# Expert blocks behind a 128-token block: gates first, down weights split last, up products in two passes

**Trace summary.** How to read it: one execution, slowest core, us unless ns; L and a number is a source line. 1 busy time by engine, 2 the same in 40 slices (tenths; PEclk the granted TensorE clock), 3 DMA queues, 4 the chain that set the end, 5 groups by cost and what they waited for, 6 DMA issues and landing times.

```text
span 1467.9 us, 37041 instructions
## 1 busy us (share of the span) xinstructions
PE 1386.1 (94%) x14160; PEld 1116.7 (76%) x14160; DVE 1082.8 (74%) x2122; ACT 844.8 (58%) x1437; POOL 402.6 (27%) x469
## 2 busy tenths in 40 slices
PE   6788889999999998999999999999999999999998
PEld 1222147777777776999999999989899898988886
DVE  3577768999999895675437777777787787766666
ACT  3788867777778775322225666666666665622221
POOL 6600064444444431022111211111111110044443
PEclk8999999999999999999999999999999999999999
DMA  9999952322322121311115778677787777454466
GB/s 332 389 394 422 410 141 59 82 66 65 78 73 65 58 74 61 112 63 43 43 30 190 240 263 277 225 259 257 255 261 250 260 252 241 157 172 136 138 221 235
DMA packets 77904, 269.53 MB, mean 184 GB/s; under 512 B 9696, under 2 KB 10336, under 8 KB 71392
## 3 DMA queue, kind: packets, MB, share of 16 engines
q1 hardware_dynamic: 61360, 224.01, 42.2%
q0 software_dynamic: 16432, 44.05, 11.7%
HBM read 224.25 MB, written 43.78 MB: 183 GB/s over the span
## 4 chain that ended last, share of the span: by engine, by line
PE 34%; DVE 9%; issue 8%; ACT 7%; DMA 3%; DVEq 0%; POOL 0%; ACTq 0%; SPq 0%; POOLq 0%
PE up_ps L599 5%; PE up_ps L600 5%; PE up_ps L601 5%; ACT w_split L1725 3%; DVE w_split L1808 3%; PE down_ps L599 3%; PE down_ps L600 3%; PE down_ps L601 3%; DMA w_stage<-packed 2%; PE S L601 2%; PE S L600 2%; PE S L599 2%; DVE h L1950 1%; DVE w_split L1809 1%; PE down_ps L2106 1%
## 5 line engine op out<-in xcount | busy, mean ns | idle before, releaser
L599 PE MATMUL up_ps<-xT_hi,w_split 128*128 128x256 f32 x1008 | 289.9, 288 | 9.5 <-DVE h L1974 9.0
L601 PE MATMUL up_ps<-xT_hi,w_split 128*128 128x256 f32 x1008 | 286.5, 284 | 0.0
L600 PE MATMUL up_ps<-xT_lo,w_split 128*128 128x256 f32 x1008 | 286.4, 284 | 0.0
L1749 ACT ACTIVATE h_hi<-h 128x256 fp32r<-128x256 f32 (+2 forms) x192 | 80.2, 418 | 243.9 <-DVE h L1950 190.6
L599 PEld LDWEIGHTS up_ps<-xT_hi,w_split 128*128 128x128 f32 x1008 | 194.4, 193 | 11.7 <-issue 11.1
L600 PEld LDWEIGHTS up_ps<-xT_lo,w_split 128*128 128x128 f32 x1008 | 194.7, 193 | 1.2
L601 PEld LDWEIGHTS up_ps<-xT_hi,w_split 128*128 128x128 f32 x1008 | 194.5, 193 | 0.0
L1693 POOL DMA_INDIRECT xr<-x_rows,ones x71 | 77.1, 1086 | 423.3 <-PE S L2130 377.6
L1725 ACT ACTIVATE w_split<-w_stage 128x1408 fp32r<-128x1408 f32 (+1 forms) x120 | 165.6, 1410 | 24.0 <-DMA w_stage<-packed 20.8
L322 DVE TENSOR_TENSOR acc<-acc,W 128x2048 f32<-128x2048 f32 x46 | 105.4, 2292 | 61.8 <-ACT W L253 60.6
L599 PE MATMUL down_ps<-w_split,h_hi 128*128 128x512 f32 x373 | 146.8, 394 | 2.3 <-DVE H L1928 2.3
(11 more groups left out here) (338 smaller groups left out, 3327.1 us busy)
## 6 DMA issues: line engine op xcount, KB each, us to landing
W<-table SPq DMA_DIRECT2D x48, 1280.0 KB, 10.5
w_stage<-packed SPq DMA_DIRECT2D x80, 704.0 KB, 5.5
w_stage<-packed SPq DMA_DIRECT2D x40, 768.0 KB, 4.4
slot_rows<-y_rows SPq DMA_DIRECT2D x32, 512.0 KB, 3.9
xr<-x_turned SPq DMA_DIRECT2D x31, 512.0 KB, 3.8
x_rows<-x SPq DMA_DIRECT2D x32, 256.0 KB, 2.0
x_turned<-x2T SPq DMA_DIRECT2D x32, 256.0 KB, 3.9
out<-H SPq DMA_DIRECT2D x32, 256.0 KB, 4.2
```

Source lines behind the costliest of these rows:

```text
L599: pe.matmul(out, a_hi, b_hi, start=first, stop=False)
L600: pe.matmul(out, a_hi, b_lo, start=False, stop=False)
L601: return pe.matmul(out, a_lo, b_hi, start=False, stop=last)
L1749: act.activation(h_hi[odd][0:f, j, :], h[0:f, j, :], ACT.Copy).then_inc(h_hi_done, 1)
```

**Starting point.**

| what | before |
|---|---|
| median of three runs | 1468.38 us (1465.48 to 1472.76) |
| the profiled execution's own time | 1470.24 us |
| its span | 1467.9 us |
| PE (TensorE) busy | 1386.1 us, 94% |
| DVE (VectorE) busy | 1082.8 us, 74% |
| ACT (ScalarE) busy | 844.8 us, 58% |
| mean granted TensorE clock | 0.987 |

**Computes.**

```python
sg = silu(jnp.einsum('bsd,fd->bsf', x, Wsg))
su = jnp.einsum('bsd,fd->bsf', x, Wsu)
shared_out = jnp.einsum('bsf,df->bsd', sg * su, Wsd)
logits = jnp.einsum('bsd,ed->bse', x, Wr)
scores = jax.nn.softmax(logits, axis=-1)
topk_scores, topk_idx = jax.lax.top_k(scores, K)
w_full = jnp.sum(jax.nn.one_hot(topk_idx, E, dtype=x.dtype) * topk_scores[..., None], axis=-2)
g = silu(jnp.einsum('bsd,efd->bsef', x, Wg))
u = jnp.einsum('bsd,efd->bsef', x, Wu)
out_e = jnp.einsum('bsef,edf->bsed', g * u, Wd)
routed_out = jnp.einsum('bsed,bse->bsd', out_e, w_full)
return routed_out + shared_out
```

**Patch.** For a half block n the gates come ahead of the split of the next block's up weights, on ScalarE and on VectorE. The split of the half block's own down weights moves from the end of the block before it into the half block, behind the split of the next block's two up pieces. On TensorE the block behind a half block begins its first four output tiles on the first half of the weights (`up_wide(..., 0)`) and does the second half in another pass; it waits for all of the half block's h first, and turns h behind both passes rather than behind the first bank.

```diff
--- before.py
+++ after.py
@@ -1777,14 +1777,17 @@
                     act.wait_ge(up_done, n * 3)
                     if n == B_FROM - 1:
                         act.wait_ge(table_summed, 1)
+                    if kind == "H":
+                        silu_half(n)
                     weights_hi(w, 0, buffer)
                     weights_hi(w, 1, buffer)
                 if kind == "H":
-                    silu_half(n)
+                    act.wait_ge(down_done, (n - 1) * 2)
+                    weights_hi(w - 1, 2, 1 - buffer)
                 else:
                     silu_full(n, odd, kind)
                 take_y(n - 1, kind_before)
-                if new:
+                if new and kind_after != "H":
 
                     act.wait_ge(down_done, n * 2)
                     weights_hi(w, 2, buffer)
@@ -1995,10 +1998,12 @@
                 w = w_of(n + 1, kind_after) if new else None
                 buffer = w_buffer(1 - odd, kind_after) if new else None
                 if new:
+                    if kind == "H":
+                        gate_half_rows(n)
                     weights_lo(w, 0, buffer)
                     weights_lo(w, 1, buffer)
                 if kind == "H":
-                    gate_half_rows(n)
+                    weights_lo(w - 1, 2, 1 - buffer)
                 elif kind_after:
                     gate_full(n, odd, kind)
                 else:
@@ -2041,21 +2046,40 @@
                     mm = pe.matmul(route_ps[:, 0:2 * SLOT_TILES], at_row[:, n, :], at_tile[:, n, :], start=(n == 0), stop=(n == SETS - 1))
                 mm.then_inc(table_summed, 1)
 
+            def up_wide(n, odd, w_all, piece):
+
+                for j in range(2):
+                    for half in range(2):
+                        at = (2 * j + half) * P
+                        for k in range(2 * piece, 2 * piece + 2):
+                            out = up_ps[j][:, half * BLOCK:(half + 1) * BLOCK]
+                            w_hi, w_lo = w_all.up_hi[:, k, at:at + P], w_all.up_lo[:, k, at:at + P]
+                            x_hi, x_lo = xT_hi[odd][:, k, :], xT_lo[odd][:, k, :]
+                            pe.matmul(out, w_hi, x_hi, start=(k == 0 and half == 0), stop=False, skip_group_check=True)
+                            pe.matmul(out, w_hi, x_lo, start=False, stop=False, skip_group_check=True)
+                            mm = pe.matmul(out, w_lo, x_hi, start=False, stop=(k == KT - 1), skip_group_check=True)
+                    if piece == 1:
+                        mm.then_inc(up_done, 1)
+
             def up_full(n, odd, kind, kind_before, w, buffer):
                 w_all = weights_of(kind, buffer)
                 pe.wait_ge(xT_lo_done, n + 1)
-                for piece in range(2):
-                    pe.wait_ge(w_lo_done[piece], (w + 1) * LO_STEPS[piece])
-
-                for j in range(2):
+                pe.wait_ge(w_lo_done[0], (w + 1) * LO_STEPS[0])
+                if kind_before == "H":
+                    pe.wait_ge(h_done, n * 4)
+                    up_wide(n, odd, w_all, 0)
+                pe.wait_ge(w_lo_done[1], (w + 1) * LO_STEPS[1])
+                if kind_before == "H":
+                    up_wide(n, odd, w_all, 1)
+                    turn_h(n - 1)
+
+                for j in range(2 if kind_before != "H" else 0):
 
                     if not is_first(n, 1):
                         after(pe, h_done, (n - 1) * 4 + j + 1)
                     for half in range(2):
                         mm = up_tile_half(pe, up_ps[j][:, half * BLOCK:(half + 1) * BLOCK], w_all, xT_hi[odd], xT_lo[odd], j * 2 * P + half * P)
                     mm.then_inc(up_done, 1)
-                    if j == 0 and kind_before == "H":
-                        turn_h(n - 1)
 
                 after(pe, h_done, (n - 1) * 4 + 3)
                 if kind == "B":
```

**Effect.** Slower: a run takes 2.1% more time than it did.

The changed kernel is slower: 1496.66 us, the median of four runs (1495.04 to 1506.83), against 1466.95 us for the kernel before in four. The ratio is 1.0214 with a 95% interval from 1.0188 to 1.024.

The account below looks back on a forecast made before the run. TensorE was taken to bound the routed stage. Seven late starts of 3.2 to 3.4 us, about 23 us, less 9 us of removed waits, leave a 14 us loss: 1483 us, range 1473 to 1493.

Parts of the forecast that it names:

- late start at the second following block's up products: Behind each half block, later-issued up weights and gates holding banks delay these products 3.2 to 3.4 us; seven times, about 23 us.
- TensorE's wait for the gated h is removed: Routed stage, behind six of seven half blocks: gates first and an early first up split remove 9.0 us of waits.
- The late split ends 7.1 us after the half block's up products: Half block's down split ends near 907.7 us, before about 901.1; next down weights land near 912.1, before 905.8.
- ScalarE waits for them in order: ScalarE awaits the next down weights before turned tokens and h; half block's down products start near 917.2 us, not 914.5.
- Less 9 us: The removed TensorE waits behind half blocks, at most about 9 us, offset the about 23 us loss, leaving 14 us.
- The other side, 1459 us: Down weights land before TensorE and ScalarE need them; new waits vanish, 9 us gain remains; faster by over 0.5%: 0.09.

**Why the prediction was wrong.**

The direction and the cause were right, and the size was too small: 1483 us with a range up to 1493 was forecast, and 1496.66 us measured. The main cause of the slowdown is that the half block's down weights, split behind the next block's up weights, hold the only staging place for down weights. The next down piece, and in SyncE's order the two up pieces behind it, are issued late, and everything up to the second following block's up products comes late. With that split moved alone the kernel took 1489.09 us against 1466.27 for the kernel before; with the whole change and a second staging place for that next down piece it took 1458.73. The step that failed is the late start at the second following block's up products: 3.2 to 3.4 us for each half block was forecast, and it was 4.8.

- **TensorE's wait for the gated h is removed, as gates follow the half block's up products at once and the first up piece is split in time.** The wait did go: 9.0 us in six places before, none after. The reason given is only part of it. With the late split alone, gates and passes as before, the first block behind a half block also started 4.80 to 5.13 us after the half block's up products, against up to 7.12 before. And with gates first and the two passes, but the down weights split early, the kernel took 1474.57 us: the first up piece was not ready in time at five places, and 10.4 us of waits stood mostly one block later.
- **The late split ends 7.1 us after the half block's up products, and the next down weights land 4.4 us behind it.** Right. At the second half block the split ended 6.9 us after them and the weights were there 11.4 us after; 11.5 was forecast. The terms named for the first part (1.3, twice 1.6 and 1.76) add up to 6.3 and not 7.1; the trace fills the gap with 0.89 us in which VectorE waits for ScalarE's split of the first up piece.
- **ScalarE waits for them in order, and the half block's down products start 16.6 us after its up products.** Right: 16.8 us (908.13 to 924.96), and 22.8 us of waits over the seven.
- **The late start at the second block's up products is 3.2 to 3.4 us, seven times, about 23 us.** This is the step that failed, by its size. The forecast counted from the second half block of the kernel before, where the time from the end of the half block's up products to that start is 16.97 us. The changed kernel took 152.2 us over the seven, 33.4 more than 7 x 16.97 = 118.8: 4.8 us each. Of the forecast's 3.2 to 3.4 us, its sum for the down products gave 2.7 (917.2 less 914.5); only 0.5 to 0.7, without a row, stood for the later up weights and their gates. Two things were missing there. The first is the end of the DMA group. At the second half block ScalarE, waiting for the second up piece, third in the group, could take it only 10.5 us behind the group's first issue (925.69 against 915.21), and the gates behind its split ended 21.1 us after the half block's up products. The second is TensorE's clock. Behind the new waits the granted clock was 0.51 to 0.75 from the half block's first down product to the next up product, and that stretch took 5.0 us in the mean instead of 2.89. With 26 matmuls into an unread bank put in that wait, the granted clock was 1.00 throughout, the seven intervals summed to 148.7 us and the kernel took 1492.16 us. So with the clock held the late start is still 4.3 us each: the chain behind the late DMAs is the larger part, and the clock adds 0.5.
- **Less 9 us.** Near: the same seven intervals of the kernel before sum to 127.1 us, 8.3 above 118.8. Against the first half block of the kernel before, 16.21 us and no wait at all, they are 13.6 above: 9.0 us of waits, about 3 us in two places where the up products behind the wait ran partly at a lower clock (10.17 and 10.18 us instead of 8.69), and about 1.6 us of smaller delays. So the net is 33.4 - 8.3 = 25.1 us where 23 - 9 = 14 was forecast. The two spans differ by 26.9 us and the two medians by 29.7.
- **The other side, 1459 us, if the down weights land before they are needed.** It did not happen in the changed kernel, but the changed kernel with a second staging place for the next block's down weights makes just that condition true. It took 1458.73 us, and the seven intervals summed to 118.2 us, 8.9 less than before.

For the clock, the Trainium skill ("TensorE: Matmul & The Clock Gate", section "Wait — 56ns, not 53.3ns?") gives 426.7 ns from one 512-column matmul to the next at 1.2 GHz and 215.7 ns at 2.4 GHz. The trace has these two levels in the half block's nine down products. From one to the next it is 0.43 us behind the wait in the changed kernel, which agrees, and 0.23 us in the kernel before, slightly above the page's figure.

Not settled: which of gates first and the two passes makes the 8.3 us that they cost together with the down weights split early (1474.57 us against 1466.27; 4.8 us of it lie between the first half block and the second block behind the last). At the second half block the trace shows the up splits ending 2.4 us later, and ScalarE taking the turned h 12.1 us after the half block's up products instead of 8.9; the two were not run apart.

**What to carry to other kernels.**

Moving a use of staged data later moves the release of its place, and with it every DMA that the issuing engine has in its queue behind the one that waits. So work out the time at which the place comes free, and follow the next two blocks and not only the engine that the change relieves. Price the last DMA of such a group by where it stands in the group, and not by the median landing of one. The Trainium skill ("DMA: Bandwidth & Descriptors", section "Rules for kernel authors") says to issue a DMA early and wait for it late; here the late split kept the issue back (7.1 us after the half block's up products instead of 0.7), and a second place of 6 KB per partition for one piece, in a tile that was not in use then, was worth 37.9 us. When a wait is taken from the first consumer, look whether it was the slack of the second.

**What the runs showed of the hardware.**

A short wait does not always cost clock. The kernel before has four waits of 2.08 us in the same place. Behind two of them TensorE ran at full clock; behind the two others the granted clock was lower. The table by windows of the kernel before shows one of each, the wait and what followed. Columns: window, its length, busy time of PE, PEld, DVE, ACT and POOL with the number of instructions, granted clock, DMA share, GB/s.

```profile
1029.60:1031.60 2.00, 0.00 (x0) 0.00 (x0) 2.00 (x5) 0.00 (x0) 1.77 (x1) 1.00 0.80 244
1031.60:1034.00 2.40, 2.36 (x12) 2.39 (x13) 1.47 (x4) 2.33 (x2) 1.15 (x2) 0.59 0.95 310
...
967.00:969.00 2.00, 0.00 (x0) 0.03 (x1) 2.00 (x5) 0.41 (x1) 1.81 (x1) 1.00 0.84 231
969.00:971.00 2.00, 2.00 (x17) 2.00 (x18) 1.51 (x3) 1.99 (x2) 1.10 (x2) 1.00 0.88 327
```

And a lower clock need not cost its full time. In the changed kernel the down products and the turning ran at 0.51 to 0.75 of the clock, 14.8 us longer from the first down product to the next up product over the seven half blocks (35.0 us against 7 x 2.89, about 1.4 us of it waits), and full clock, held by 26 matmuls put into the wait ahead of each half block's down products, gave back 3.5 us: the gates behind the late DMAs ended hardly earlier.
